# Convolution taps that read the projected channels in PSUM, on eight cores

## The diff under test

ScalarE no longer copies the projected channels to SBUF; it copies their last three columns alone (`raw_end`). The three taps of VectorE read the bank directly, each on the columns for which its source lies in the same lead. The bank is set free by the last tap of its two blocks, and no longer by ScalarE's first product. What the first three columns need of the lead before is weighed on GpSimd (`weigh_end`, three products and two sums of up to 128 x 4 x 3) and added by VectorE (`add_end`), which replaces `keep_halo`. The Silu of the convolution waits for `add_end`. The taps stand together in VectorE's list, from -46.8 to -42.4, ahead of `dt_last` (-39.9) in every lead but the first (-46.8). In the tiles, y's second part is decayed in its own bank, and the joining addition reads it there. TensorE's list isn't changed. Declarations are left out of the diff.

```diff
@@ -476,16 +481,17 @@
 
         def copy_channels(at, use, blocks):
             def copy(u):
-                wait(act, halo_ready, u)
+                wait(act, end_ready, u)
                 bank_filled(act, at, use, u)
-                nc.scalar.copy(pre[:, blocks, TAPS - 1:], bank[:, at, :].rearrange("p (n s) -> p n s", n=2))
+                nc.scalar.copy(raw_end[:, blocks, :],
+                               bank[:, at, :].rearrange("p (n s) -> p n s", n=2)[:, :, G * P - TAPS + 1:])
 
                 act.wait_ge(conv_loaded, CONV_LOADED)
                 wait(act, xc_ready, u)
                 for j, n in enumerate(range(blocks.start, blocks.stop)):
                     last = A(conv[:, n, :], bank[:, at, j * G * P:(j + 1) * G * P], ACT.Identity,
                              scale=conv_w[:, n, TAPS - 1:TAPS], bias=conv_b[:, n:n + 1])
-                last.then_inc(bank_read[at], 1)
+                last.then_inc(conv_begun[at], 1)
             return copy
 
         def decay(u):
...
@@ -502,7 +508,7 @@
             wait(act, g_ready, G * (u - 1))
             A(z_gate[:, u % 2, :, :].rearrange("p g c -> p (g c)"), bank[:, 1, :], ACT.Silu).then_inc(bank_read[1], 1)
             wait(act, yoff_ready, G * (u - 1))
-            act.wait_ge(conv_ready, 4 * (u + 1))
+            act.wait_ge(conv_ready, u + 1)
             A(xc[:, u % 2, :, :], conv[:], ACT.Silu).then_inc(xc_ready, 1)
             nc.scalar.preload_act_table_set(LN_EXP_SET)
 
...
@@ -655,13 +661,28 @@
                                spread(decays[:, i // G % DECAYS, OF_TILE, of_tile(i)], HP),
                                ALU.mult).then_inc(state_scaled, 1)
 
-        run(tiles=[(13.1, inputs_of_tile), (24.0, scale_state)])
+        def weigh_end(u):
+            if u == NS - 1:
+                return
+            pool.wait_ge(conv_begun[0], u + 1)
+            pool.wait_ge(conv_begun[1], u + 1)
+            pool.wait_ge(conv_ready, u + 1)
+            for out, k in ((from_end, 0), (from_two, 1), (from_one, 2)):
+                last = POOL.tensor_tensor(out[:], raw_end[:, :, k:], conv_w[:, :, k:k + 1]
+                                          .to_broadcast([P, 4, TAPS - 1 - k]), ALU.mult)
+            last.then_inc(end_products, 1)
+            pool.wait_ge(end_products, u + 1)
+            POOL.tensor_tensor(from_end[:, :, 0:2], from_end[:, :, 0:2], from_two[:], ALU.add).then_inc(end_sums, 1)
+            pool.wait_ge(end_sums, u + 1)
+            POOL.tensor_tensor(from_end[:, :, 0:1], from_end[:, :, 0:1], from_one[:], ALU.add).then_inc(end_ready, 1)
+
+        run(leads=[(-20.0, weigh_end)], tiles=[(13.1, inputs_of_tile), (24.0, scale_state)])
 
     def vector(dve, early):
         V = nc.vector
         V.memset(eps_col[:], LN_EPS)
         V.memset(ones_row[:], 1.0)
-        V.memset(pre[:, :, 0:TAPS - 1], 0.0)
+        V.memset(from_end[:], 0.0)
         V.memset(state[:], 0.0).then_inc(zeroed, 1)
 
         def means_of_x(k):
...
@@ -772,26 +793,31 @@
             at, use = (0, "bc") if blocks == (2, 3) else (1, "x")
 
             def one(u):
+                d = TAPS - 1 - k
                 for j, n in enumerate(blocks):
-                    taps = pre[:, n, k:k + G * P]
                     if k == 0:
-                        bank_taken(dve, at, use, u)
+                        dve.wait_ge(conv_begun[at], u + 1)
                     else:
                         dve.wait_ge(tap_done, tap_count[u, n, k - 1])
-                    V.scalar_tensor_tensor(out=conv[:, n, :], in0=taps, scalar=conv_w[:, n, k:k + 1],
-                                           in1=conv[:, n, :], op0=ALU.mult, op1=ALU.add
-                                           ).then_inc(tap_done if k < TAPS - 2 else conv_ready, 1)
+                    step = V.scalar_tensor_tensor(
+                        out=conv[:, n, d:], in0=bank[:, at, j * G * P:(j + 1) * G * P - d],
+                        scalar=conv_w[:, n, k:k + 1], in1=conv[:, n, d:], op0=ALU.mult, op1=ALU.add)
                     if k < TAPS - 2:
+                        step.then_inc(tap_done, 1)
                         taps_so_far[0] += 1
                         tap_count[u, n, k] = taps_so_far[0]
+                if k == TAPS - 2:
+                    step.then_inc(bank_read[at], 1)
             return one
 
 
         taps_so_far, tap_count = [0], {}
 
-        def keep_halo(u):
-            dve.wait_ge(conv_ready, 4 * (u + 1))
-            V.tensor_copy(pre[:, :, 0:TAPS - 1], pre[:, :, G * P:G * P + TAPS - 1]).then_inc(halo_ready, 1)
+        def add_end(u):
+            bank_taken(dve, 0, "bc", u)
+            bank_taken(dve, 1, "x", u)
+            wait(dve, end_ready, u)
+            V.tensor_tensor(conv[:, :, 0:TAPS - 1], conv[:, :, 0:TAPS - 1], from_end[:], ALU.add).then_inc(conv_ready, 1)
 
         def make_gates(u):
             if u > 0:
...
@@ -841,14 +867,15 @@
             bank_taken(dve, 1, "sums", i // G)
             V.tensor_tensor(as_heads(y_off[:]), as_heads(bank[:, 6, 0:DI]),
                             spread(decays[:, of, TO_TOKEN, heads], HP), ALU.mult)
-            V.tensor_tensor(as_heads(y_in[:]), as_heads(bank[:, 6, DI:2 * DI]),
-                            spread(decays[:, of, IN_BLOCK, heads], HP), ALU.mult).then_inc(yoff_decayed, 1)
-            dve.wait_ge(yoff_decayed, i + 1)
-            V.tensor_tensor(y_off[:], y_off[:], y_in[:], ALU.add).then_inc(yoff_joined, 1)
+            of_block = bank[:, 6, DI:2 * DI]
+            V.tensor_tensor(as_heads(of_block), as_heads(of_block),
+                            spread(decays[:, of, IN_BLOCK, heads], HP), ALU.mult).then_inc(yin_decayed, 1)
+            dve.wait_ge(yin_decayed, i + 1)
+            V.tensor_tensor(y_off[:], y_off[:], of_block, ALU.add).then_inc(yoff_decayed, 1)
 
         def add_y(i):
             dve.wait_ge(ytoken_ready, i + 1)
-            dve.wait_ge(yoff_joined, i + 1)
+            dve.wait_ge(yoff_decayed, i + 1)
             if i >= G:
                 bank_filled(dve, 0, "g", i // G - 1)
             V.tensor_tensor(y[:, i % G, :], y_off[:], bank[:, 3, DI:2 * DI], ALU.add).then_inc(y_ready, 1)
...
@@ -914,8 +941,8 @@
 
         run(leads=[(-63.3, normalise_x), (-46.5, other_means), (-72.7, widen_c), (-30.8, copy_gates), (-51.4, dt_raw),
                    (-48.1, dt_sum, -50.0), (-39.9, dt_last, -46.8), (-33.3, split_sums, -43.1), (-46.8, tap((2, 3), 0)),
-                   (-44.8, tap((2, 3), 1)), (-34.7, tap((2, 3), 2)), (-38.2, tap((0, 1), 0)), (-37.3, tap((0, 1), 1)),
-                   (-34.7, tap((0, 1), 2)), (-16.9, keep_halo), (-15.3, make_gates)],
+                   (-44.8, tap((2, 3), 1)), (-43.9, tap((2, 3), 2)), (-43.2, tap((0, 1), 0)), (-42.8, tap((0, 1), 1)),
+                   (-42.4, tap((0, 1), 2)), (-42.0, add_end), (-15.3, make_gates)],
             tails=[(25.5, mean_of_y), (27.3, gate_y), (37.7, add_output), (37.8, gate_h2), (41.2, shift_h2),
                    (54.0, first_rest), (63.2, second_rest)],
             tiles=[(1.1, mix_heads(0)), (1.3, mix_heads(1)), (4.3, decay_y_off), (6.5, add_state), (9.4, add_y)],
```

More of the change, by code:

```diff
@@ L194, in state_space_and_qkv @@
     seg_rhs = keep["seg_rhs"]
-    pre = sb("pre", [P, 4, TAPS - 1 + G * P])
+    raw_end = sb("raw_end", [P, 4, TAPS - 1])
+    from_end = sb("from_end", [P, 4, TAPS - 1])
+    from_two = sb("from_two", [P, 4, TAPS - 2])
+    from_one = sb("from_one", [P, 4, TAPS - 3])
     conv = sb("conv", [P, 4, G * P])
@@ L208, in state_space_and_qkv @@
     y_off = sb("y_off", [P, DI])
-    y_in = sb("y_in", [P, DI])
     y = sb("y", [P, G, DI])
@@ L265, in state_space_and_qkv @@
     seg_built = [sem(f"seg_built{k}") for k in range(2 * G)]
+    conv_begun = [sem(f"conv_begun{k}") for k in range(2)]
     tap_done = sem("tap_done")
     conv_ready = sem("conv_ready")
-    halo_ready = sem("halo_ready")
+    end_products = sem("end_products")
+    end_sums = sem("end_sums")
+    end_ready = sem("end_ready")
     xc_ready = sem("xc_ready")
@@ L286, in state_space_and_qkv @@
     yoff_decayed = sem("yoff_decayed")
-    yoff_joined = sem("yoff_joined")
+    yin_decayed = sem("yin_decayed")
     y_ready = sem("y_ready")
```

## The program it belongs to

```python
h = _layernorm(x) * (1 + ca) + sa
zxbcdt = h @ in_proj_w.T
z, xBC, dt = zxbcdt[..., :256], zxbcdt[..., 256:768], softplus(zxbcdt[..., -32:] + dt_bias)
xp = jnp.pad(xBC, ((0, 0), (3, 0), (0, 0)))
acc = conv_b
for k in range(4):                     # a causal convolution of each channel over the tokens
    acc = acc + xp[:, k:k + l, :] * conv_w[:, k]
x, Bm, Cm = split(silu(acc))           # 256, 128 and 128 channels
y = ssd_chunked(x * dt, A * dt, Bm, Cm)   # 32 heads of 8 channels, a running state of 128 x 256
y = layernorm(y) * ln_w * silu(z)
x = x + ga * (y @ out_proj_w.T)
# then x + gb * (attention, 16 heads; top-2 of 8 experts, FF 256)
```

## Baseline

| what | value |
|---|---|
| median of 3 runs | 292.43 us (292.34 to 294.11) |
| span of the profiled execution, slowest core | 290.1 us (cores: 287.9 to 290.1 us) |
| TensorE matmul busy | 230.1 us, 79% |
| VectorE busy | 228.6 us, 79% |
| ScalarE busy | 161.5 us, 56% |
| GpSimd busy | 61.9 us, 21% |
| VectorE busy in 23 to 118 us | 82.95 us of 95 us |
| VectorE busy in 132 to 165 us | 30.93 us of 33 us |
| TensorE matmul busy in 165 to 240 us | 71.82 us of 75 us |

### Profiler output for the unedited kernel

One profiled execution on the slowest core, in us unless ns is written; L12 is line 12 of the kernel. 1 busy time (PEld: TensorE's weight loads), 2 busy tenths in 40 slices (PEclk: granted clock), 3 DMA queues, 4 the chain that ended last, 5 costly groups with the idle time before them and its releaser, 6 DMA issues.

```text
span 290.1 us, 6538 instructions; the slowest of 8 cores (287.9 to 290.1 us)
## 1 busy us (share of the span) xinstructions
PE 230.1 (79%) x2512; PEld 146.6 (51%) x2512; DVE 228.6 (79%) x545; ACT 161.5 (56%) x293; POOL 61.9 (21%) x88
## 2 busy tenths in 40 slices
PE   1877799398878777736453799999999899999994
PEld 1555456285665454403130444444444437989993
DVE  2497897989998887799989889898898823458554
ACT  4464587138838753512310378989889795646210
POOL 9002518806561877400000000000000000000000
PEclk9975879859997999975775599999999999999998
DMA  5947210001001625110425760000000000000000
GB/s 106 242 112 125 49 12 5 2 0 17 3 0 34 160 55 136 49 32 24 108 68 122 207 240 2 3 3 0 2 2 0 2 2 0 2 1 1 20 0 18
DMA packets 26643, 14.28 MB, mean 49 GB/s; under 512 B 13332, under 2 KB 25236, under 8 KB 26228
## 3 DMA queue, kind: packets, MB, share of 16 engines
q1 hardware_dynamic: 26612, 13.86, 19.4%
HBM read 11.04 MB, written 3.60 MB: 50 GB/s over the span
## 4 chain that ended last, share of the span: by engine, by line
PE 37%; DVE 18%; issue 17%; POOL 17%; ACT 6%; DMA 2%; SPq 1%; DVEq 0%; POOLq 0%; ACTq 0%
PE bank L1465 9%; PE bank L1452 8%; DVE row_max L1603 8%; POOL x_pad L638 7%; POOL x_to L648 5%; PE bank L1435 5%; PE bank L1481 4%; PE bank L1385 4%; DVE row_max L1607 2%; POOL x_dt L631 2%; DMA w_in<-in_in_proj_T 2%; ACT seg_mix L1552 2%; POOL x_ds L643 2%; DVE conv L781 2%; PE bank L1393 1%
## 5 line engine op out<-in xcount | busy, mean ns | idle before, releaser
L1552 ACT ACTIVATE seg_mix<-bank 128x1024 f32<-128x1024 f32 x64 | 62.5, 1026 | 24.9 <-PE bank L1435 24.6
L1607 DVE TENSOR_REDUCE row_max<-bank 128x1 f32<-128x512 f32 (+1 forms) x72 | 45.8, 683 | 3.6 <-PE bank L1385 3.3
L1385 PE MATMUL bank<-k,q 64*128 64x512 bf16 (+1 forms) x160 | 35.3, 397 | 13.9 <-DVE row_max L1603 13.1
L1452 PE MATMUL bank<-seg_mix,v 128*32 128x256 f32 x512 | 34.6, 388 | 0.0
L1603 DVE TENSOR_REDUCE row_max<-bank 128x2 f32<-128x1024 f32 (+1 forms) x28 | 32.4, 1216 | 0.4 <-PE bank L1385 0.4
L1435 PE MATMUL bank<-q,k 64*128 64x256 bf16 x256 | 28.1, 282 | 1.1 <-ACT seg_mix L1552 0.7
L781 DVE SCALAR_TENSOR_TENSOR conv<-pre,conv_w,conv 128x256 f32<-128x256 f32 x48 | 24.0, 559 | 1.0 <-ACT conv L486 1.0
L1686 DVE TENSOR_TENSOR seg_rhs<-seg_rhs,bank 128x512 f32<-128x512 f32 x16 | 11.0, 687 | 16.6 <-ACT seg_rhs L1537 15.3
L1385 PEld LDWEIGHTS bank<-k,q 64*128 64x128 bf16 x160 | 10.1, 103 | 26.9 <-DVE row_max L1603 19.9
L1537 ACT ACTIVATE seg_rhs<-bank 128x512 f32<-128x512 f32 x16 | 9.6, 597 | 23.5 <-PE bank L1465 23.4
L638 POOL TENSOR_TENSOR x_pad<-rows,dt 32x256 f32<-32x256 f32 x32 | 21.5, 673 | 2.0
(11 more groups left out here) (205 smaller groups left out, 447.9 us busy)
## 6 DMA issues: line engine op xcount, KB each, us to landing
k<-k_stack SPq DMA_DIRECT2D x3, 512.0 KB, 4.9
q<-q_stack SPq DMA_DIRECT2D x4, 256.0 KB, 5.3
x_pad<-in_w_T SPq DMA_DIRECT2D x1, 1024.0 KB, 7.4
xc<-in_w_T SPq DMA_DIRECT2D x1, 1024.0 KB, 11.0
x_to<-in_w_T SPq DMA_DIRECT2D x1, 1024.0 KB, 12.9
seg_rhs<-in_neg_delta SPq DMA_DIRECT2D x4, 192.0 KB
k_stack<-qk_part SPq DMA_DIRECT2D x4, 192.0 KB, 2.1
x_all<-in_u_own SPq DMA_DIRECT2D x1, 512.0 KB, 6.5
```

The lines of the kernel that those rows point to most:

```text
L1385: last = MM(bank[:, bank_of[entry] + beside, i * (end - begin):(i + 1) * (end - begin)], q[half_rows(odd), pair, queries(of, slice(t * P, ...
L1452: last = MM(bank[32 * h:32 * h + 32, 6, 0:COLS], v_pad[:, kt, u % QUADS * HEADS + h, :], probs[:, n % RING, slot_of(h), :], start=(kt == 0 ...
L1552: A(probs[:, n % RING, :, :].rearrange("p h s -> p (h s)"), bank[:, 2 * (n % 2):2 * (n % 2) + 2, :].rearrange("p k s -> p (k s)"), ACT.Exp ...
L1607: V.tensor_reduce(row_max[:, of, r, t * HEADS + heads.start:t * HEADS + heads.stop:heads.step], frm.rearrange("p (h s) -> p h s", h=len(he ...
```

## Measured

The edit cost 4.5% of the run time.

The changed kernel took 306.18 us (median of 4 runs, 304.83 to 306.79), the kernel before 292.78 us beside it: a ratio of 1.045, 95% interval 1.042 to 1.049, so 13.4 us slower. The prediction was 293.6 us. The span of the profiled execution is 304.5 us on its slowest core (298.9 to 304.5 us over all cores).

The account below looks back on a forecast made before the run. VectorE was taken to set the pace in the first 120 us, with TensorE waiting in order for banks. The sum 5.0 + 0.7 - 4.5 = +1.2 us gave 293.6 us, between 288.8 and 298.0.

Parts of the forecast that it names:

- The first lead pays: First lead: step sums, exponentials, z's projection and z's Silu line up after the taps, delaying the convolution's Silu; costs 5.0 us.
- Later leads hide this: Leads after the first: the wait for held banks adds nothing, since step sizes come late there anyway.
- The fourth lead pays 0.7 us for the tail's turns: Fourth lead: the first tail's turns wait for the same held banks, about 0.7 us more.
- VectorE gets 8 us back: VectorE: 48 taps at about 0.43 us free 6 us, y's eight joining additions at 0.41 us another 2 us.
- Of these, 4.5 us count: Whole kernel: of VectorE's 8 us freed, about 4.5 us shorten the time, since VectorE isn't always the limit.

## Afterwards

### Why the prediction was wrong

**The main cause of the measured 13.4 us** is that TensorE came to wait for VectorE's taps, in two ways that cover each other. The banks of the projected channels are held until the last tap, so the step sums and z's projection can't start before it; and the taps were put together ahead of the step sizes and of the addition to the state, for which TensorE also waits. With VectorE's list alone changed, the taps reading SBUF and ScalarE freeing the banks as before, the kernel took 309.4 us, 16.2 us more than the kernel before. Both banks held, with the taps late again in the second and third lead and GpSimd's weighing out of the way, took 307.7 us, 14.8 us more. In the first lead it is the bank: the new list alone lost nothing there, and freeing bank 1 early gave back 3.0 of the 6.0 us. Undoing one of the two in the changed kernel brought little back: 308.9 us with the taps late in two leads, 304.2 us with x copied and bank 1 free early. With the x channels copied to SBUF again, their taps late and GpSimd's weighing (of what the first three columns need of the lead before) placed behind the third tile's inputs, the kernel took 295.0 us, 2.1 us more than the kernel before. The shares therefore don't add up, and no single number belongs to either.

Point by point:

- *The first lead pays: the sums start when the taps end, and Silu starts near 27.6 us, 5.0 us late.* The mechanism was right, the term was too small: 28.92 us for 22.60 us, 6.3 us late. The taps ended as forecast (22.4 us), but the batch of 14 sums, taken at its old 1.77 us, took 3.25 us.
- *"Later leads hide this, since there the step sizes come late anyway."* This is the step that failed: it put at nothing what measured 7.1 us. Between the input of the second lead and the first tile's product with `x_to` a further 4.1 us were lost, the third lead added 1.1 us, and the fourth 2.6 us, of which 0.7 us had been counted. The step sizes come late because eight more taps stand ahead of them. The forecast took the new list as given and never asked what waits behind the moved taps. In the second lead `dta` (the step sizes that the sums take) came at 43.0 us for 35.0 us, 2.0 us beyond what the first lead had lost, and the sums then took 3.09 us for 1.67 us, at a granted clock of 0.50 for 1.00. With the list alone changed, the kernel lost 4.5 us up to that tile and 16.2 us in all.
- *The fourth lead pays 0.7 us for the tail's turns.* No row stood behind this size. The lead lost 2.6 us. In the changed kernel TensorE's turn waited 2.27 us for the taps, and the step sizes came 3.6 us later beyond what was lost already (98.04 us for 83.28 us, against 82.95 us for 71.75 us at that lead's input).
- *VectorE gets 8 us back, with taps at 0.43 us.* The tap took 0.47 us; 0.41 us was the time of a plain product, another operation. Summed up the size was nearly right: the taps' busy time fell from 24.0 to 19.3 us and that of the joining additions from 5.6 to 3.4 us, 6.9 us together.
- *Of these, 4.5 us count.* This was a guess, and no run shows any of it as time: the kernel of 295.0 us, in which B and C are still read in the bank and y is joined there, was 2.1 us slower than the kernel before. In the kernel before VectorE was busy in 83 us of the 95 us from 23 to 118 us, but TensorE, which works through its own list in order, decided when the next tile began. In 23 to 57 us of the changed kernel VectorE was busy for 18.39 us of 34 us (29.37 us before): it waited too.
- *GpSimd's part* wasn't in the forecast. In the changed kernel the weighing held up the third tile's inputs (68.5 us for 50.6 us), but `x_to` was complete at 74.6 us and TensorE came to it at 77.8 us, so TensorE didn't wait for it there; no run moved the weighing in the changed kernel alone. Once the taps were late and x copied, it was the limit: moving it gave 7.3 us (302.3 to 295.0 us).

Where the faster reads come from is seen in the kernel before: four taps beside GpSimd's products took 3.15 us (from 51.14 us), four with GpSimd idle 1.64 us (from 60.27 us). With one input in PSUM no tap took over 480 ns, and GpSimd's `x_pad` products went from 673 to 622 ns. The Trainium skill, "SBUF — State Buffer", section "SBUF: two separate sides", states that VectorE and GpSimd share one pair of ports, which a VectorE operation with two SBUF inputs and a GpSimd operation that reads SBUF hold one at a time. The trace agrees.

With x copied, its taps late and GpSimd idle beside them, a tap took 468 to 473 ns on the copy and 467 to 472 ns on the bank. With x copied and its taps early, some of them beside GpSimd, it took 562 to 566 ns on the copy and 470 to 476 ns on the bank. So the copy never made a read faster. What it gave, for 0.61 us of ScalarE, is that bank 1 was free before the first tap instead of after the last. The Trainium skill, "VectorE: DVE Perf Modes", section "Rules for kernel authors", advises for elementwise work on a matmul's output either to accept the read from PSUM or to copy to SBUF first where many operations follow. The copy of x fits that advice, 304.2 us for 306.2 us with nothing else changed, though for a reason of this kernel.

### What to carry to other kernels

A copy out of PSUM buys more than a faster or slower read: it ends the claim on the bank. Before taking it away, list what passes through that bank next, and price the wait from the last reader's end, in every stage. When a change also moves work in an in-order list, ask for each moved piece what stands behind it and who waits for that; a short wait placed one entry too early (GpSimd's weighing) can hold up a whole tile. And where undoing one suspect changes nothing, a second one may be covering it: undo both before acquitting either.

### What the runs showed of the hardware that was not expected

The same batch of 14 small matmuls took nearly twice as long in the second lead after the change, 3.09 us for 1.67 us. The windows of the second lead's batch (window, us, busy of PE, PEld, DVE, ACT, POOL, granted clock, DMA share, GB/s), changed kernel:

```profile
44.40:47.60 3.20, 3.16 (x16) 2.97 (x14) 2.14 (x5) 0.01 (x1) 0.00 (x0) 0.50 0.10 13
```

and the kernel before:

```profile
35.90:37.60 1.70, 1.69 (x16) 1.55 (x14) 1.70 (x5) 0.00 (x0) 0.00 (x0) 1.00 0.00 0
```

The granted clock was 0.50, the 1.2 GHz level, in the one and 1.00, 2.4 GHz, in the other. TensorE had been idle 3.27 us ahead of the sums in the changed kernel, 2.07 us in the kernel before; with VectorE's list alone changed it was idle for 5.4 us, and the batch again took 3.09 us at 0.50. So the longer waits came with 1.4 us more for the batch behind them; that the wait brings the lower clock is read from these stretches and not shown by a run of its own. It isn't a cost of the change everywhere: the kernel before has the same 3.09 us at 0.50 in its third lead, where TensorE had stood 3.97 us for the state shortly before. In the first lead of the changed kernel the batch took 3.25 us although the profile gives a granted clock of 1.00 for that stretch; why is not settled.
